# Expert rows of a mixture-of-experts stage scattered into expert order during attention, and read back by plain loads

**Profile.** The page is one execution under the profiler, slowest core; times in us unless marked ns, Lnnn a source line. Parts: engine busy times, 40 slices in busy tenths (PEclk is TensorE's granted clock), DMA queues, the critical chain, the costliest instruction groups (busy, mean ns, idle before and its releaser), DMA issues.

```text
span 304.0 us, 7421 instructions
## 1 busy us (share of the span) xinstructions
PE 247.0 (81%) x2051; PEld 175.3 (58%) x2052; DVE 132.3 (44%) x505; ACT 126.7 (42%) x513; POOL 116.1 (38%) x101
## 2 busy tenths in 40 slices
PE   8686989999999999672589799989899999998200
PEld 6575777878878887261346455555555555555100
DVE  0652425397787887748613233223223323323100
ACT  1543558768769668300034233233333333333000
POOL 1240000000000000000064687787777777887610
PEclk9999999999999999677589999999999999999855
DMA  7999999920010110100022533544443453455452
GB/s 270 384 415 451 455 347 248 300 69 19 19 39 2 39 36 3 36 7 29 2 75 46 97 64 60 90 79 65 73 78 63 77 89 63 72 92 71 63 91 60
DMA packets 15591, 35.23 MB, mean 116 GB/s; under 512 B 4256, under 2 KB 11424, under 8 KB 14944
## 3 DMA queue, kind: packets, MB, share of 16 engines
q0 software_dynamic: 7776, 11.10, 21.8%
q1 hardware_dynamic: 6928, 21.33, 19.6%
q10 hardware_dynamic: 864, 2.50, 2.2%
HBM read 27.51 MB, written 9.37 MB: 121 GB/s over the span
## 4 chain that ended last, share of the span: by engine, by line
PE 55%; DMA 21%; DVE 12%; issue 5%; ACT 1%; POOL 1%; SPq 1%; POOLq 0%; DVEq 0%
PE bank L1136 14%; DMA XN<-rows,IDX 13%; PE bank L957 9%; PE bank L1160 7%; PE bank L1014 5%; DMA STAGE<-wq 5%; PE bank L1002 3%; PE bank L1125 3%; PE bank L985 3%; PE bank L975 2%; DVE WORK L600 2%; PE bank L1149 2%; DVE WORK L839 1%; PE bank L901 1%; DMA out<-WORK,IDX 1%
## 5 line engine op out<-in xcount | busy, mean ns | idle before, releaser
L1136 PE MATMUL bank<-WGU,XN 128*128 x156 | 67.8, 557 | 0.0
L292 POOL TENSOR_TENSOR RSTD<-VE,MH 128x1 f32<-128x1 f32 x8 | 4.3, 542 | 112.8 <-DVE VE L619 112.8
L320 POOL DMA_INDIRECT XN<-rows,IDX x39 | 38.5, 988 | 13.5 <-issue 7.3
L1160 PE MATMUL bank<-STAGE,CA 112*128 x156 | 40.0, 379 | 0.0
L429 ACT ACTIVATE WORK<-bank,NM 128x64 f32<-128x64 f32 x128 | 38.0, 328 | 2.2 <-DVE NM L590 2.1
L1136 PEld LDWEIGHTS bank<-WGU,XN 128*128 128x128 f32 x156 | 26.4, 189 | 17.4 <-issue 14.6
L329 POOL DMA_INDIRECT out<-WORK,IDX x20 | 31.8, 1590 | 11.1 <-issue 5.3
L829 DVE TENSOR_TENSOR WORK<-WORK,bank 128x224 f32<-128x224 f32 x39 | 15.1, 387 | 45.6 <-ACT WORK L513 45.6
L1014 PE MATMUL bank<-N,WORK 128*128 128x256 f32 x128 | 33.7, 410 | 0.3 <-ACT WORK L365 0.3
L329 POOL DMA_INDIRECT odd<-WORK,IDX x19 | 30.1, 1586 | 8.5 <-issue 8.5
L957 PE MATMUL bank<-XNT,M 128*128 128x128 f32 x256 | 31.1, 275 | 2.6 <-issue 2.6
(11 more groups left out here) (134 smaller groups left out, 331.9 us busy)
## 6 DMA issues: line engine op xcount, KB each, us to landing
WGU<-wgu SPq DMA_DIRECT2D x1, 7168.0 KB, 33.8
STAGE<-wd SPq DMA_DIRECT2D x1, 3584.0 KB, 21.5
STAGE<-wq SPq DMA_DIRECT2D x4, 512.0 KB, 15.3
STAGE<-woT SPq DMA_DIRECT2D x2, 1024.0 KB, 20.4
WORK<-kcqT_a SPq DMA_DIRECT2D x2, 512.0 KB, 9.1
X<-x ACTq DMA_DIRECT2D x2, 512.0 KB, 8.8
odd<-ZERO SPq DMA_DIRECT2D x1, 1024.0 KB, 23.9
out<-X SPq DMA_DIRECT2D x8, 128.0 KB, 1.7
```

Of the source, the lines that this page charges most:

```text
L320: gp.indirect_dma_start(out=XG[:, k, :], out_offset=None, in_=rows, in_offset=bass.IndirectOffsetOnAxis(ap=rows_of, axis=0)).then_inc(gath ...
L1136: last = pe.matmul(bank[2 + j % 2][:, 0:2 * F], XGT[:, j % 2, c, :], WGU[:, bass.ds(e, 1), c, :].rearrange("p a f -> p (a f)"), start=(c = ...
L1160: last = pe.matmul(bank[6 + j % 2][:, 0:D], ACT_T[:, j % 2, c, :], WD[:, bass.ds(e, 1), c, :].rearrange("p a f -> p (a f)"), start=(c == 0 ...
```

**Old kernel.**

| | before |
|---|---|
| runs | 308.22, 310.15, 311.39 us (median 310.15) |
| profiled execution | 305.76 us, of which the span is 304.0 us |
| TensorE matmul | 247.0 us busy (81%) |
| TensorE weight load | 175.3 us (58%), overlaps matmul |
| VectorE | 132.3 us (44%) |
| ScalarE | 126.7 us (42%) |
| GpSimd | 116.1 us (38%) |
| mean granted TensorE clock | 0.933 |

**Task.**

```python
def ffn(x, router_w, expert_bias, gate_proj, up_proj, down_proj):   # x is (16, 64, 256), layer-normalised
    logits = jnp.einsum('bsh,eh->bse', x, router_w) + expert_bias    # 16 experts
    scores = jax.nn.softmax(logits, axis=-1)
    top_w, top_idx = jax.lax.top_k(scores, 4)
    top_w = top_w / jnp.sum(top_w, axis=-1, keepdims=True)
    g = jnp.einsum('bsh,khe->bske', x, gate_proj)                    # 256 -> 224
    u = jnp.einsum('bsh,khe->bske', x, up_proj)
    out = jnp.einsum('bske,keh->bskh', jax.nn.silu(g) * u, down_proj)
    sel = jnp.take_along_axis(out, top_idx[..., None], axis=2)
    return jnp.sum(sel * top_w[..., None], axis=2)
x = x + attention(layernorm(x), ctx_512, ...)
x = x + ffn(layernorm(x), ...)
```

**Change tried.**

- `rows` in DRAM becomes a table in expert order, with 1152 rows of room for each of 16 experts, and a row grows by one number, the token's. SyncE fills the first 128 rows of each expert, and 128 rows behind the table, with zeros and an off-range token number, ahead of the load of WGU.
- During attention, GpSimd scatters each token tile four times (one indirect DMA for each of the top four), to the slots that the running rank gives. The one-hot matrices, the inversion and the token-order stores are gone. XE has three buffers.
- A tile of an expert is now 128 adjacent rows of DRAM, so SyncE loads it with a plain DMA whose first row it reads from a table. The last tile of an expert reads further back where needed, and a mask sends rows already done off range.
- ScalarE makes the index of the adding DMA from the loaded row's token number (`index`), later in the step than before.
- The transposes, logits and ranks use other PSUM banks and places; the logits stand after two of eight projection matmuls, and after the last attention tile ahead of all. ScalarE's Silu is called once before the expert stage.
- The first eight rounds of four expert tiles run without a branch per tile. The two sums and the adding DMA at the end stay.

```diff
-XR = D + E
+XR = D + E + 1
+CAP = B * S + P
+ROWS = E * CAP
...
+SURE = B * S * TOPK // P // UN
...
+            sp.wait_ge(setup, 4)
+            sp.dma_start(rows[0:ROWS, :].rearrange("(e c) i -> c e i", c=CAP)[0:P, :, :],
+                         PADR[:, :].unsqueeze(1).to_broadcast([P, E, XR])).then_inc(padded, 16)
+            sp.dma_start(rows[ROWS:ROWS + P, :], PADR[:, :]).then_inc(padded, 16)
             sp.dma_start(WGU[:, :, :, :], wgu).then_inc(ld["wgu"], 16)
...
-                    sp.wait_ge(x1_done, t + 1)
-                    sp.dma_start(out[bass.ts(t, P), :], X[:, bass.ds(t, 1), :].rearrange("p a i -> p (a i)")).then_inc(x1_stored, 16)
-
-                    sp.wait_ge(l2_done, t + 1)
-                    sp.dma_start(rows[bass.ts(t, P), 0:D], XE[:, 0:D]).then_inc(row_stored, 16)
-                if not no_tile(t - 1):
-                    sp.wait_ge(wt_done, t)
-                    sp.dma_start(rows[bass.ts(t - 1, P), D:XR], XE[:, D:XR]).then_inc(weight_stored, 16)
-
...
+            for t in range(T):
+                sp.wait_ge(x1_done, t + 1)
+                sp.dma_start(out[t * P:(t + 1) * P, :], X[:, t, :]).then_inc(x1_stored, 16)
+
+            for k in range(XB):
+                sp.wait_ge(sent[k], 16 * TOPK * len(range(k, T, XB)))
+            sp.wait_ge(tab_ready, 3)
+            used = tiles_used(mybir.EngineType.SP)
+
+            def load(q, j, row):
+
+                g = UN * q + j
+                k = j % UN
+                if positive(g - UN + 1):
+                    sp.wait_ge(xg_done, g - UN + 1)
+                    sp.wait_ge(wc_done, g - UN + 1)
+                    sp.wait_ge(idx_ready, g - UN + 1)
+                sp.dma_start(XG[:, k, :], rows[bass.ds(row, P), :]).then_inc(gathered[k], 16)
+
+            def steps(q, ks):
+                for k, row in zip(ks, first_rows(mybir.EngineType.SP, UN * q + ks[0] + 1, len(ks))):
+                    load(q, k + 1, row)
+
...
+            def place(t):
+
+                if no_tile(t):
+                    return
+                if t == 0:
+                    gp.wait_ge(padded, 32)
+                gp.wait_ge(l2_done, t + 1)
+                gp.wait_ge(wt_done, t + 1)
+                gp.wait_ge(place_done, t + 1)
+                for k in range(TOPK):
+                    gp.indirect_dma_start(out=rows, out_offset=bass.IndirectOffsetOnAxis(ap=PLACE[:, t % XB, k:k + 1], axis=0),
+                                          in_=XE[:, t % XB, :], in_offset=None).then_inc(sent[t % XB], 16)
+
+            for t in range(T + 1):
                 rstd2(t)
-
-            gp.wait_ge(row_stored, 16 * T)
-            gp.wait_ge(weight_stored, 16 * T)
+                place(t - 1)
+
             gp.wait_ge(x1_stored, 16 * T)
...
-            def gather(q, j, rows_of):
-                k = j % UN
+            def add(q, j):
                 g = UN * q + j
                 if outside(g):
                     return
 
-                met((xg_done, g - UN + 1), (wc_done, g - UN + 1), (idx_ready, g - AHEAD + 1))
-                gp.indirect_dma_start(out=XG[:, k, :], out_offset=None, in_=rows,
-                                      in_offset=bass.IndirectOffsetOnAxis(ap=rows_of, axis=0)).then_inc(gathered[k], 16)
-
-            def add(q, j, rows_of):
-                g = UN * q + j
-                if outside(g):
-                    return
-
-                met((scaled, g + 1), (added[j % 2], nth_add(q, j - 2)))
+                met((scaled, g + 1), (idx_ready, g + 1), (added[j % 2], nth_add(q, j - 2)))
                 gp.indirect_dma_start(out=out if j % 2 == 0 else odd,
-                                      out_offset=bass.IndirectOffsetOnAxis(ap=rows_of, axis=0),
+                                      out_offset=bass.IndirectOffsetOnAxis(ap=IDX[:, j % UN:j % UN + 1], axis=0),
                                       in_=YW[:, j % UN, :], in_offset=None, bounds_check=B * S - 1, oob_is_err=False,
                                       compute_op=ALU.add).then_inc(added[j % 2], 16)
 
-            for j in range(AHEAD):
-                gather(0, j, SLOT[:, j, 0:1])
-
...
+            act.wait_ge(setup, 4)
+            act.activation(DUMMY[:, :], PADR[:, 0:1], ACT.Silu).then_inc(warm, 1)
+            act.wait_ge(tab_ready, 3)
+            act.wait_ge(mask_ready, 1)
             used = tiles_used(mybir.EngineType.Activation)
-            act.wait_ge(slots_ready, 2)
-
...
+            def index(q, j):
+
+                g = UN * q + j
+                if outside(g):
+                    return
+                act.wait_ge(gathered[j % UN], nth_gather(q, j))
+                n = nth_add(q, j - UN)
                 if positive(n):
-                    act.wait_ge(added[k % 2], n)
-                act.activation(IDX[:, k % UN, :], SLOT[:, bass.ds(g + AHEAD, 1), :].rearrange("p a i -> p (a i)"),
-                               ACT.Copy).then_inc(idx_ready, 1)
+                    act.wait_ge(added[j % 2], n)
+                act.activation(IDX[:, j % UN:j % UN + 1], MASK[:, bass.ds(g, 1)], ACT.Identity,
+                               bias=XG[:, j % UN, D + E:XR]).then_inc(idx_ready, 1)
...
                 dve.wait_ge(l2_rstd, t + 1)
-                if positive(t):
-                    dve.wait_ge(xt2_done, t)
-                    dve.wait_ge(row_stored, 16 * t)
-                xt = X[:, bass.ds(t, 1), :].rearrange("p a i -> p (a i)")
-                dve.tensor_scalar(XN2[:, :], xt, MV2[:, 0:1], RSTD2[:, :], ALU.subtract, ALU.mult).then_inc(l2_done, 1)
+                k = t % XB
+                if t >= XB:
+                    dve.wait_ge(xt2_done, t - XB + 1)
+                    dve.wait_ge(sent[k], 16 * TOPK * (t // XB))
+                    dve.tensor_scalar(XE[:, k, D + E:XR], XE[:, k, D + E:XR], float(XB * P), None, ALU.add).then_inc(tok_done, 1)
+                dve.tensor_scalar(XE[:, k, 0:D], X[:, t, :], MV2[:, 0:1], RSTD2[:, :], ALU.subtract, ALU.mult).then_inc(l2_done, 1)
...
+                dve.tensor_tensor(RK[:, :], bank[6][:, D + P:D + P + E], RUN[:, :], ALU.add).then_inc(rk, 1)
+                dve.wait_ge(rk, 2 * t + 1)
+                dve.tensor_tensor(RUN[:, :], bank[6][:, D + P + E:D + P + 2 * E], RUN[:, :], ALU.add).then_inc(rk_read, 1)
                 dve.tensor_tensor(OR[:, :, :], OH[:, :, :], RK[:, :].unsqueeze(1).to_broadcast([P, TOPK, E]),
                                   ALU.mult).then_inc(rk, 1)
-                dve.wait_ge(rk, r + 2)
-                dve.tensor_reduce(RK4[:, :], OR[:, :, :], AX.X, ALU.add).then_inc(rk, 1)
...
-            def rank_rows(t, k):
-
-                if k == 0:
-                    dve.wait_ge(rk, 7 * t + 7)
-                    dve.wait_ge(inv_done, t + 1)
-                    dve.wait_ge(ej_done, t + 1)
-                dve.tensor_scalar(OHS[:, k, :], IOTAH[:, :], S4F[:, k:k + 1], None, ALU.is_equal).then_inc(ohs_done, 1)
-                dve.tensor_scalar(VEJ[:, k, :], IOTAH[:, :], EJ4[:, k:k + 1], TOK[:, :],
-                                  ALU.is_equal, ALU.mult).then_inc(ohs_done, 1)
-
-            def rank(t):
-                if no_tile(t):
-                    return
-                rank_split(t)
-                for k in range(TOPK):
-                    rank_rows(t, k)
-                dve.wait_ge(ohs_done, 8 * t + 8)
-                dve.tensor_scalar(TOK[:, :], TOK[:, :], float(P), None, ALU.add).then_inc(tok_done, 1)
+                dve.wait_ge(rk, 2 * t + 2)
+                if t >= XB:
+                    dve.wait_ge(sent[t % XB], 16 * TOPK * (t // XB))
+                with nc.allow_low_precision(reason="a sum of one whole number and of zeros is exact"):
+                    dve.tensor_reduce(PLACE[:, t % XB, :], OR[:, :, :], AX.X, ALU.add).then_inc(place_done, 1)
 
             def step(i, first=False):
-                rank(i - 3)
...
-            rank(T - 3)
             router(T - 2)
             weights(T - 2)
             residual(T - 1)
             tally(T - 2)
             norm2(T - 1)
-            rank(T - 2)
             router(T - 1)
+            weights(T - 1)
             tally(T - 1)
...
                     for j in range(4):
                         output_weights(j)
-                for q in range(NP // 2):
+                soon = 2 if i < T else 0
+                for q in range(soon):
                     project(i - 1, q)
                 logits(i - 2)
-                for q in range(NP // 2, NP):
+                for q in range(soon, NP):
                     project(i - 1, q)
-                ranks(i - 2)
-                invert(i - 3)
                 transposed(i, 0)
                 for q in range(4):
                     query(i + 1, 0, q)
                 transposed(i, 1)
                 for q in range(4):
                     query(i + 1, 1, q)
+                if not no_tile(i - 1):
+                    pe.wait_ge(x1_done, i)
+                ranks(i - 2)
                 if first:
                     pe.wait_ge(n_evac, 4)
```

(116 more changed lines are left out.)

133 lines of the change are left out of this document (49 added, 84 removed).

**Estimate beforehand.** It took TensorE's work, broken by late gathers from GpSimd, to bound the expert stage and TensorE to limit attention. 310.15 - 13 (experts) - 2.5 (to 156.1 us) - 0.7 (attention) = 294 us, between 287 and 303.

**Outcome.** Faster: a run takes 5.7% less time than it did.

| | before | after |
|---|---|---|
| median of the runs | 309.19 us (4 runs, 307.93 to 311.39) | 292.92 us (4 runs, 289.91 to 296.0) |
| ratio | | 0.943, 95% interval 0.933 to 0.954 |
| profiled execution's span | 304.0 us | 287.8 us |

A forecast was written before the change was run, and what follows sets the result against it.

The forecast's parts named there:

- the 13 that were forecast for it: Expert stage: 125.2 us for 39 tiles becomes 112 us at 2.87 us a tile, 13 us saved.
- a tile would take 2.87 us: Expert stage: with gathers off GpSimd, 2.87 us a tile, a little over TensorE's 2.81 us; 3.21 us before.
- the events that the prediction named: Expert stage, bounded in the profile before at 156.1 and 281.3 us: 125.2 us for 39 tiles.
- the new loads as free of waits: Expert stage: SyncE issues plain loads in place of GpSimd's gathers; a plain 128 KB transfer lands in 1.7 us.
- the rounds without branches: Expert stage: the branches between most tiles go too, within the 13 us saved; no size of its own.
- The chain of adds: Expert stage: adds wait for their predecessor of the same kind, 5.4 us for two tiles, 2.7 us for one.
- Attention: Attention: TensorE stays the limit, VectorE's saving and GpSimd's 32 scatters are hidden; worth 0 to 1 us, 0.7 summed.
- a way to slower: Attention: scatters and fills obstruct it, 2 us lost in each of eight tiles; with experts near 3.2 us a tile, 313 us.
- The handover: Between the stages: one-hot work and last weights' store (2.10 us) go, four 1.2 us scatters come; net 2.5 us saved to 156.1.

The follow-up runs named there:

- the fastest variant: Changed kernel with the token number copied early and the branch per expert tile put back in all rounds; 279.38 us, ratio 0.912 to before.
- two kernels with the same attention code: Changed kernel with the token number copied early (283.80 us), and the same with all branches put back (279.38 us).
- the three variants of the changed kernel: Changed kernel with token number copied early (283.80 us); that with loads issued by GpSimd (293.93 us); early copy with all branches back (279.38 us).

**Why the prediction was right in sum and wrong in its parts.**

The forecast was 294 us, from 310.15 us, and the kernel took 292.9 us where the kernel before took 309.2 us. That the sum came out so near is in part luck: the expert stage gave 7.7 us of the 13 that were forecast for it, attention 3.7 us instead of 0.7, and the start (1.4 us) and the end (1.3 us) were not in the sum at all.

**The main cause: GpSimd's in-order queue paced the expert stage, and the change took the gathers, half of its DMAs there, away.** In the kernel before every expert tile cost GpSimd a gather and an add:
```profile
202.35 0.99 POOL L320 DMA_INDIRECT XN<-rows,IDX  x1 [0.30 <-DVE WORK L839]
203.64 1.59 POOL L329 DMA_INDIRECT out<-WORK,IDX  x1 [0.30 <-ACT IDX L493]
205.53 0.99 POOL L320 DMA_INDIRECT XN<-rows,IDX  x1 [0.30 <-issue]
```
0.99 + 0.30 + 1.59 + 0.30 = 3.18 us, and the next gather begins 3.18 us after the last: the queue is full, though its engine is shown busy for only 78% of the stage. The stage ran at 3.25 us a tile, while TensorE needs 2.81 us. The gather at 202.35 had had its index since 196.48 us and its buffer since 193.78 us; in the middle of the stage a gather was issued 8.6 us after its buffer was free (median), 0.3 us after the add ahead of it. With the gathers alone replaced by plain loads that SyncE issues, and everything else left as it was, the loads were issued 0.1 us after the buffer was free, the expert stage ran at 2.79 us a tile and the kernel took 286.1 us beside 306.0 us (that kernel loads the same 128 rows each time, so it shows the timing alone). With plain loads put back into GpSimd's queue, in a kernel whose stage ran at 2.85 us a tile with them on SyncE, it ran at 3.06, and its 110.4 us became 117.8 us. So the queue costs time even without indirect addressing, 0.21 us a tile; how much of the rest is due to the gathers themselves was not measured alone. Of the 16.2 us between the two traces the expert stage gave 7.7.

**The prediction sized this wrongly.** It held that the gathers, which GpSimd issued late, broke TensorE's work, and that without them a tile would take 2.87 us, 13 us less in all. The direction and the mechanism held, but the estimate of 2.87 us missed: 3.00 us was measured, and between the events that the prediction named the stage went from 125.2 us to 117.1 us, 8.1 us less. (Its 3.21 us for a tile before came from dividing by 39 tiles a stretch that does not hold all of each; from one transposition to the next it was 3.25 us.) The step that failed was to take the new loads as free of waits. The diff has SyncE wait for the index too before it loads a buffer again, and ScalarE makes this index late in the step. SyncE waited for it 34 times, the loads behind it took 2.9 to 3.2 us to land where they are in the chain, and TensorE's weight loads for the transpositions waited for the rows 19 times, 7.1 us in all (25 times and 18.1 us before). With the token number copied out early, so that the buffer no longer waits for the index, the rate fell from 3.00 to 2.85 us, the stage by 5.1 us, and the kernel took 283.8 us. With the branches put back on top it fell to 2.79 us: the rounds without branches, which the prediction named as part of the gain, cost 0.06 us a tile. Both together took the stage from 115.5 to 107.8 us: the changed kernel leaves 7.7 us of it unused.

**The chain of adds did not bind, and its bound was too high.** The prediction held that adds of one kind, each waiting for the one before it, could not go under 2.7 us a tile, as 1.59 us of issue and 3.8 us to landing make 5.4 us for two tiles. But the 3.8 us run from the start of the issue and hold the 1.59 us already, so the chain needs about 3.8 us for two tiles. In the fastest variant, at 2.79 us a tile, every add began at least 1.7 us after its predecessor had landed (tiles 9 to 36). Below 2.79 us, where TensorE is the limit, no run went.

**Attention was mis-sized.** The prediction gave it 0 to 1 us, on the ground that TensorE was the limit and VectorE's saving would be hidden. It is right that the saving on VectorE was hidden: the one-hot work ended just as the next scores were ready. But TensorE wasn't the limit in every part of a step. It stood idle for 0.39 us ahead of the transposes in each of the last five steps, since VectorE's router, in order ahead of the normalisation, waited for logits that TensorE made only after four of the eight projection matmuls. The chain before shows it, as it leaves TensorE for 2.5 us of router and normalisation work in a step (83.14 to 85.68 us). Seven steps went from 81.8 to 79.0 us with the change, and to 78.4 us with the earlier logits alone in the kernel before. The rest of the change was not needed for it. What follows the last step's first transposition gave another 0.9 us; that stretch took 12.6 us and 10.1 us in two kernels with the same attention code, at a granted clock of 0.50 and of 1.00 in the same four microseconds, so the 0.9 us are not put down to the change.

**The start was missed.** The change also moves a wait: TensorE stood idle for 2.62 us ahead of the first query matmuls until the small router weights had landed, and now waits for them where they are used. The first attention transposition came 1.4 us earlier (37.8 us; the three variants of the changed kernel had it at 37.0 to 37.2 us). With this alone changed in the kernel before, the gap vanished, the transposition came at 37.1 us and the whole time fell by 0.5%, interval 0.0 to 1.0%. The fills of the table, 2.2 MB written ahead of the large weight load, were named as a way to slower; the starts with them (37.0 to 37.8 us) and without them (37.1 us) show no loss from them in this stretch.

**The handover came out near its forecast.** Predicted 2.5 us less, measured 2.1 us from the last output projection to the first expert transposition: the one-hot work of the last tiles and the late store of weights went, and four scatters of 0.97 us each, with 2.5 us to land, came. The end gave 1.3 us that was not forecast. It is not that less was left for GpSimd: its last add began 4.1 us after TensorE's last matmul before and 4.2 us after. Some 1.0 us of it lies behind the landing of the last transfer, from which the trace goes on for 4.2 us before and 3.2 us after; the reason stays open.

**What to carry to other kernels.**

An engine whose busy share is 78% may be full: add the fixed gaps between its instructions, and compare the sum with the distance from one to the next of the same kind. A queue that holds both loads for what comes and stores of what is done couples the two; plain loads go to an engine with nothing else to do, and there each semaphore that a load waits for has to be looked up for when it is raised, as one late reader of a buffer takes back what the new queue gave. Where an in-order engine waits for a small result of another, ask what stands behind that wait: moving four small matmuls forward by two places was worth 3.3 us over seven steps here.

**What the runs showed of the hardware.**

- On GpSimd a gather or scatter of 128 rows took 0.99 us and an adding scatter 1.55 to 1.60 us. A plain load of 136.5 KB took 0.58 us alone, or some 1.15 us of which 0.55 us lay beside the end of an add. Its rows landed 3.3 us after the issue; from SyncE the same load landed in 2.1 us (median of the variants that did not wait for the index; 2.6 us in the changed kernel).
- Branches around every tile on all five engines cost the expert stage nothing: 2.81 us from tile to tile with them, and one tile in four 0.2 us longer without. The likely reason, that TensorE fetches six expert numbers at once at the head of a round of four, was not tested.
- TensorE's granted clock at the end of attention, between 122 and 126 us, was 0.50 in one kernel and 1.00 in another with the same attention code. The stretch from the last step's first transposition to the last projection was 2.5 us longer at the lower clock (12.6 and 10.1 us), as much as some of the effects sought, and only a comparison stretch by stretch keeps it apart.
- 32 scatters of 137 KB each beside attention cost it little: seven steps took 79.0 us with them, and 78.4 us without.
